# Five chunks of 4, 4, 3, 2 and 3 batches in place of four of 4, attention at other places of the pass, and the last norm with cells of its own

**Profiler page.** The page is one execution under the profiler, slowest core; times in us unless marked ns, Lnnn a source line. Parts: engine busy times, 40 slices in busy tenths (PEclk is TensorE's granted clock), DMA queues, the critical chain, the costliest instruction groups (busy, mean ns, idle before and its releaser), DMA issues.

```text
span 419.6 us, 5448 instructions
## 1 busy us (share of the span) xinstructions
PE 388.0 (92%) x1968; PEld 333.0 (79%) x1968; DVE 255.8 (61%) x727; ACT 145.0 (35%) x312; POOL 121.0 (29%) x159
## 2 busy tenths in 40 slices
PE   3999999999999999979999999999999999988840
PEld 3778898899888998968889989788899888766730
DVE  7958737355585334794675348846734487575863
ACT  3512312221215243322244544223355333054162
POOL 6101030030023500052648100745380002183045
PEclk9999989999999999999999999999999999999985
DMA  8100000300002300601444103434241030106024
GB/s 223 34 2 0 2 0 0 102 1 2 0 0 102 100 2 0 195 7 54 73 125 122 31 27 87 139 80 85 89 126 51 0 107 20 50 5 98 1 75 126
DMA packets 26943, 24.54 MB, mean 58 GB/s; under 512 B 2978, under 2 KB 20260, under 8 KB 26916
## 3 DMA queue, kind: packets, MB, share of 16 engines
q1 hardware_dynamic: 23348, 17.90, 13.7%
q0 software_dynamic: 2752, 6.29, 7.3%
q10 hardware_dynamic: 816, 0.00, 0.1%
HBM read 15.28 MB, written 8.91 MB: 58 GB/s over the span
## 4 chain that ended last, share of the span: by engine, by line
PE 75%; DVE 15%; ACT 4%; POOL 3%; issue 1%; DMA 1%; SPq 0%; DVEq 0%; POOLq 0%; ACTq 0%
PE yps L699 23%; PE left L767 21%; PE left L789 15%; PE att L699 7%; DVE tv L1229 3%; PE att L755 2%; POOL rstd L399 2%; ACT r L534 1%; PE att L796 1%; PE yps L1008 1%; DVE smg L1296 1%; DVE tv L1223 1%; DVE y L1204 1%; DMA r<-in_adj_dram 1%; DVE y2l L1195 1%
## 5 line engine op out<-in xcount | busy, mean ns | idle before, releaser
L699 PE MATMUL yps<-rh,kth 128*128 128x384 f32 x192 | 65.8, 343 | 0.0
L699 PE MATMUL yps<-rl,kth 128*128 128x384 f32 x192 | 64.6, 337 | 0.0
L699 PE MATMUL yps<-rh,ktl 128*128 128x384 f32 x192 | 64.6, 336 | 0.0
L1195 DVE TENSOR_TENSOR y2l<-yps,y2h 128x256 fp32r<-128x256 f32 x32 | 13.5, 423 | 52.0 <-ACT y L550 51.8
L1187 DVE TENSOR_TENSOR ktl<-left,kth 128x512 fp32r<-128x512 f32 x32 | 22.1, 689 | 36.6 <-ACT kth L527 36.6
L385 POOL CAST xh<-xraw 128x512 fp32r<-128x512 f32 x15 | 9.8, 652 | 112.7 <-DMA xraw<-in_x_dram 90.4
L549 ACT ACTIVATE y2h<-yps 128x256 fp32r<-128x256 f32 x32 | 12.3, 384 | 73.4 <-PE yps L699 73.2
L699 PEld LDWEIGHTS yps<-rh,kth 128*128 128x128 f32 x192 | 36.4, 190 | 0.7 <-issue 0.2
L699 PEld LDWEIGHTS yps<-rl,kth 128*128 128x128 f32 x192 | 36.4, 189 | 0.5
L699 PEld LDWEIGHTS yps<-rh,ktl 128*128 128x128 f32 x192 | 36.3, 189 | 0.0
L527 ACT ACTIVATE kth<-left 128x512 fp32r<-128x512 f32 x32 | 19.0, 594 | 40.0 <-PE left L767 40.0
(11 more groups left out here) (297 smaller groups left out, 937.7 us busy)
## 6 DMA issues: line engine op xcount, KB each, us to landing
xraw<-in_x_dram SPq DMA_DIRECT2D x16, 256.0 KB, 4.0
x_rows<-y SPq DMA_DIRECT2D x12, 256.0 KB, 2.2
r<-x_rows SPq DMA_DIRECT2D x3, 1024.0 KB, 8.2
out_dram<-r SPq DMA_DIRECT2D x12, 256.0 KB, 2.3
u_rows_d<-tv SPq DMA_DIRECT2D x6, 256.0 KB, 2.1
r<-in_adj_dram SPq DMA_DIRECT2D x4, 256.0 KB, 3.9
out_dram<-xraw SPq DMA_DIRECT2D x4, 256.0 KB, 2.3
r<-u_rows_d,small POOLq DMA_INDIRECT x12, 5.5
```

The source lines that it names most:

```text
L699: mm = pe.matmul(out_ap, l, r, start=(i == 0), stop=(i == len(todo) - 1))
L1195: dve.tensor_tensor(y2l[:, rows, cols], ps[:, :, 2 * D:3 * D], y2h[:, rows, cols].bitcast(F32), ALU.subtract)
```

**Timings so far.**

| | us |
|---|---|
| median of 3 runs (lowest to highest) | 421.94 (420.91 to 422.14) |
| the profiled execution / its span | 421.42 / 419.6 |
| busy: TensorE | 388.0 (92% of the span) |
| busy: VectorE | 255.8 (61%) |
| busy: ScalarE | 145.0 (35%) |
| busy: GpSimd | 121.0 (29%) |

**Task.**

```
x: (16 batches, 512 nodes, 128) float32;  adj: (512, 512);  256 edges src -> dst among nodes
# layer 1: eight Euler steps h <- h + dt*(alph*0.5*(adj@h - h) + h@w_eff - h + x0), h0 = x @ fc_w.T + fc_b
x = layernorm(x + euler8(x))
# layer 2: graph attention over the 256 edges, 4 heads
Xq, Xv = x @ W_lin.T, x @ W_val.T
e = sum(leaky_relu(Xq[src] + Xq[dst]) * a) + log(adj[src, dst] + 1e-8)
attn = softmax of e over the edges of one src
x = layernorm(x + segment_sum(attn * Xv[dst], src) @ W_out.T)
```

**Change tried.** The chunks hold 4, 4, 3, 2 and 3 batches, and all offsets and widths follow from `SIZE`. In the passes the attention of the chunk before is placed anew: the head product (`attention`) stands ahead of the last `rights` in passes of four batches, and between `s_tile`s in passes of three; that of chunk 2 is put off from pass 3 to pass 4, the output projections (`u_tile`) of chunks 1 and 3 to the following pass or the tail. The last chunk's second norm has statistics, mean, variance and scale in the cells that the first norm used (`ln_slot`), and the wait of GpSimd and VectorE for the norm of the chunk before is gone. In the tail the previous chunk's norm is placed before the last chunk's value weighting, not after it. The 23 filling matmuls of the tail read `pick` in place of `y2h`. The deferred statements of ScalarE and VectorE follow the same order as TensorE's (left out below).

```
+    SIZE = (4, 4, 3, 2, 3)
+    CHUNKS = len(SIZE)
+    B0 = tuple(sum(SIZE[:c]) for c in range(CHUNKS + 1))
+    PAIR0 = tuple(sum((n + 1) // 2 for n in SIZE[:c]) for c in range(CHUNKS + 1))
...
+    LEFT0 = tuple(2 * B0[c] + 2 * NT * c for c in range(CHUNKS + 1))
...
+        def src_rows(t):
+            return sl[:, ET + t, :].bitcast(F32)
...
+        def slot(c, b):
+            return (B0[c] + b) % 2
+
+        def s_job(c):
+            return 2 * SIZE[c]
+
+        def out_job(c):
+            return 2 * SIZE[c] + NT
+
+        def pair(cc, p):
+            return slice(2 * p, min(2 * p + 2, SIZE[cc]))
+
+        def pairs(cc):
+            return range((SIZE[cc] + 1) // 2)
+
+        def width(cc):
+            return SIZE[cc] * D
+
+        def ln_slot(k, cc):
+            return 0 if cc == CHUNKS - 1 else k
...
+        def u_bank(cc, t):
+            return att[t] if cc in (0, CHUNKS - 1) else yps[:, 2 + t, :]
+
+        def weighted_bank(cc, p):
+            return att[p] if cc != 2 else yps[:, p, :]
...
             for c in range(1, CHUNKS):
+                if c == 3:
+                    store_u(c - 2)
                 store_x1(c - 1)
+                if c == 4:
+                    store_u(c - 2)
+                if c + 1 < CHUNKS:
+                    reload_x(c + 1)
                 if c >= 2:
                     store(c - 2)
-                if c + 1 < CHUNKS:
-                    reload_x(c + 1)
                 prefill(c - 1)
-                store_u(c - 1)
+                if c == 1:
+                    store_u(0)
+            store_u(CHUNKS - 2)
             store(CHUNKS - 2)
...
+                    rsqrt(0, c - 1, 0, 2)
+                    if c in (2, 3):
+                        gather_z(c - 2, range(0, 1))
+                    rsqrt(0, c - 1, 2, 2)
+                    if c in (2, 3):
+                        gather_z(c - 2, range(1, 3))
+                    if c == 4:
+                        av_split(c - 2)
+                    if c != 4 and SIZE[c] > 2:
+                        split_x(c, 2)
                     gather_ends(c - 1)
+                    if c in (2, 3):
+                        gather_z(c - 2, range(3, NT))
+                    if c == 4:
+                        split_x(c, 2)
+                        gather_z(c - 2, range(NT))
                     if c >= 2:
                         rsqrt(1, c - 2, 0, 2)
                         rsqrt(1, c - 2, 2, 2)
-                split_x(c, 3)
+                if SIZE[c] > 3:
+                    split_x(c, 3)
                 if c + 1 < CHUNKS:
                     pool.wait_ge(x_loaded, 16 * NT * (c + 2))
                     split_x(c + 1, 0)
                     split_x(c + 1, 1)
-                if attend:
-                    for p in range(2):
-                        pool.wait_ge(av_hi, 2 * (c - 1) + p + 1)
-                        pool.tensor_tensor(avl[:, 2 * p:2 * p + 2, :], vv[:, 2 * p:2 * p + 2, :],
-                                           avh[:, 2 * p:2 * p + 2, :].bitcast(F32), ALU.subtract).then_inc(av_lo, 1)
+                if c in (1, 2, 4):
+                    av_split(c - 1)
...
-                pool.wait_ge(ln_done[1], NT * cc)
...
+                i = ln_slot(k, cc)
                 act.wait_ge(ln_shift[k], NT * cc + t + 1)
-                for b in range(CB):
+                for b in range(SIZE[cc]):
                     cols = slice(b * D, (b + 1) * D)
                     ins = act.activation(tiles[:, t, cols], (tiles[:, t, cols] if bank is None else bank[:, cols]), ACT.Identity,
-                                         bias=shift[:, k, t, b:b + 1], scale=rstd[:, k, t, b:b + 1])
+                                         bias=shift[:, i, t, b:b + 1], scale=rstd[:, i, t, b:b + 1])
                 ins.then_inc(ln_done[k], 1)
...
+                    for i, (l, r) in enumerate(passes(p3h[:, m, cols], p3l[:, m, cols], zh[:, m, 0:width(c)], zl[:, m, 0:width(c)])):
+                        mm = pe.matmul(ps[:, 0:width(c)], l, r, start=(m == 0 and i == 0), stop=(m == NT - 1 and i == 2))
...
+                n, prev = SIZE[c], c - 1
+                m = SIZE[prev]
+                out_tile(prev, 0)
+                out_tile(prev, 1)
+                out_tile(prev, 2)
+                if c == 3:
+                    u_tile(c - 2, 0)
+                    u_tile(c - 2, 1)
+                pe.wait_ge(x_loaded, 16 * NT * (c + 1))
+                if c == 1:
+                    pe.wait_ge(bias_copied, 1)
+                elif c == 2:
+                    pe.wait_ge(u_copied, ET * (c - 1))
+                elif c == 3:
+                    pe.wait_ge(v_weighted, PAIR0[c - 1])
+                else:
+                    pe.wait_ge(sm_step, SM * (c - 2) + 1)
+                    pe.wait_ge(v_copied, PAIR0[c - 1])
+                turn_x(c, 0)
+                out_tile(prev, 3)
+                turn_x(c, 1)
+                baby(c, 0, 1, p1h, p1l)
+                if c == 4:
+                    attention(c - 2, weighted_bank(c - 2, 0), weighted_bank(c - 2, 1))
+                baby(c, 0, 2, p2h, p2l)
+                baby(c, 1, 1, p1h, p1l)
+                if c == 4:
+                    u_tile(c - 2, 0)
+                    u_tile(c - 2, 1)
+                baby(c, 1, 2, p2h, p2l)
+                if c == 4:
+                    pe.wait_ge(v_weighted, PAIR0[c - 1])
+                rights(c, 0, 0)
+                if c >= 3:
+                    pe.wait_ge(u_copied, ET * (c - 1))
+                rights(c, 0, 1)
+                if n > 2:
+                    pe.wait_ge(xt_free, B0[c] + 2)
+                    turn_x(c, 2)
+                    baby(c, 2, 1, p1h, p1l)
+                else:
+                    rights(c, 1, 0)
+                turn_ends(prev, 0)
+                pe.wait_ge(xt_free, B0[c] + min(n, 3))
+                turn_ends(prev, 1)
+                if n > 2:
+                    baby(c, 2, 2, p2h, p2l)
+                else:
+                    rights(c, 1, 1)
+                lin(prev, 0, gh, gl, att)
+                if n > 2:
+                    rights(c, 1, 0)
+                else:
+                    s_tile(c, 0)
+                if m > 2:
+                    pe.wait_ge(q_leaky, PAIR0[prev] + 1)
+                    turn_ends(prev, 2)
+                if m > 3:
+                    pe.wait_ge(v_copied, PAIR0[prev] + 1)
+                    turn_ends(prev, 3)
+                if n > 2:
+                    rights(c, 1, 1)
+                else:
+                    s_tile(c, 1)
+                if m > 2:
+                    pe.wait_ge(v_copied, PAIR0[prev] + 1)
+                    lin(prev, 1, gh, gl, att)
+                if n == 4:
+                    baby(c, 3, 1, p1h, p1l)
+                    scores(prev, att[0])
+                    pe.wait_ge(v_copied, PAIR0[c])
+                    turn_x(c, 3)
+                    baby(c, 3, 2, p2h, p2l)
+                    rights(c, 2, 0)
+                    rights(c, 2, 1)
+                    pe.wait_ge(xt_free, B0[c + 1])
+                    attention(prev, *att)
+                    rights(c, 3, 0)
+                    rights(c, 3, 1)
+                    s_tile(c, 0)
+                    s_tile(c, 1)
+                    u_tile(prev, 0)
+                    u_tile(prev, 1)
+                    s_tile(c, 2)
+                    s_tile(c, 3)
+                elif n == 3 and m > 2:
+                    rights(c, 2, 0)
+                    scores(prev, att[0])
+                    rights(c, 2, 1)
+                    s_tile(c, 0)
+                    s_tile(c, 1)
+                    s_tile(c, 2)
+                    attention(prev, *att)
+                    s_tile(c, 3)
+                elif n == 3:
+                    scores(prev, att[0])
+                    rights(c, 2, 0)
+                    rights(c, 2, 1)
+                    s_tile(c, 0)
+                    attention(prev, *att)
+                    s_tile(c, 1)
+                    s_tile(c, 2)
+                    s_tile(c, 3)
+                else:
+                    s_tile(c, 2)
+                    scores(prev, att[0])
+                    s_tile(c, 3)
...
+                out_tile(cc, 0)
+                u_tile(cc - 1, 0)
+                u_tile(cc - 1, 1)
+                for t in range(1, NT):
                     out_tile(cc, t)
...
+                z_stats(cc - 1, 0)
+                z_stats(cc - 1, 1)
+                moments(1, cc - 1, 0, 2)
+                for b in range(SIZE[cc]):
                     gather_lo(cc, b, yps[:, b, :], *((gh[:, b, :], gl[:, b, :]) if b < 2 else (kth[:, 0, b - 2, :], ktl[:, 0, b - 2, :])))
                 leaky(cc, 0, att[0])
                 leaky(cc, 1, left[0])
                 softmax_max(cc, yps[:, 0, 0:E])
                 softmax_sum(cc)
-                for p in range(2):
+                z_stats(cc - 1, 2)
+                z_stats(cc - 1, 3)
+                for p in pairs(cc):
```

(229 more changed lines are left out.)

589 lines of the change are left out of this document (252 added, 337 removed).

**Predicted.** TensorE was taken to bound the kernel up to about 403 us, then a serial tail of small operations. 5.5 + 3 + 3 - 1 - 3 = 7.5 us off 421.9 gave 414.5 us, range 409 to 420 us.

**Outcome.** Slower: a run takes 7.0% more time than it did.

The changed kernel took 452.24 us (median of 4 runs, 450.23 to 452.51) against 422.04 us before (4 runs, 420.91 to 424.00): a ratio of 1.0698, 95% interval 1.0669 to 1.0728.

What follows compares the result with a forecast made beforehand.

Steps and rivals of the forecast that it cites:

- The last norm with cells of its own takes 5.5 us off the end: Tail: with its own cells GpSimd begins the last norm at about 403.3 us, not 408.78 us; about 5.5 us gained.
- The placement of attention gives back most of 3.4 us of waits: Attention's head products: placed behind more independent matmuls, most of TensorE's 3.4 us wait before them goes; 3 us gained.
- The tail has a quarter less to do, 3 us: Tail: three batches, not four, mean a quarter fewer gathers and narrower copies and splits; an estimated 3 us gained.
- Narrower long products cost 1 us: Each chunk's 96 long matmuls: with narrower columns they take 89 us, not 88; about 1 us lost.
- One more pair of boundaries and of small products costs 3 us: Fifth chunk: one more pair of score and value products and of boundaries with less matmul time; 3 us lost.
- The way to the other side: Two-batch pass too short, last pass waiting on tail work: some 10 us, ending at 424 us; slower had chance 0.08.

**Why the prediction of 414.5 us was wrong.**

The main cause of the 30 us (a forecast of 7.5 us less, a measured 30.2 us more): in the new order of the passes and of the tail, ScalarE, VectorE and GpSimd do a second norm that nobody waits for yet ahead of operands that TensorE waits for. With that norm moved behind them in passes 2 and 3, put back to its old place in the tail, and one half-tile put ahead of it in pass 4, and the chunks left at 4, 4, 3, 2 and 3, the kernel took 427.3 us and not 452.2. The first move alone was worth 9.8 us (442.4 us), the second alone 13.1 us (439.2 us). About five sixths of the loss are shown in this way; what remains hangs on the five chunks and is only in part accounted for below.

- "The last norm with cells of its own takes 5.5 us off the end." Right in kind, too large: the cells (the places for a norm's statistics and scale) alone, in the kernel of four equal chunks, gave 418.5 us against 421.7, 3.2 us. The estimate had the last norm start at 403.3 us, 1 us after its first tile was complete, and did not see that GpSimd still had the previous chunk's scale to work out, until 404.94 us (its power took 1.69 us per pair of tiles). In the changed kernel the end is indeed close behind TensorE's last product (about 9.6 us, against 16 us before), but the price was paid ahead of it: the previous chunk's norm had been placed before the last chunk's ends and values, which made two waits of 6.5 and 6.2 us.
- "The placement of attention gives back most of 3.4 us of waits." Nearly right by itself: the waits before the head products fell to 1.0 us, and one of 0.4 us came in the tail, so 2.0 us were gained and not 3.
- "The tail has a quarter less to do, 3 us." The way was right, and hidden: the tail took 63.0 us instead of 61.0 us, but 50.4 us once the previous chunk's norm was put back, 10.6 us less than before. The forecast of cells and narrower tail together was 8.5 us; as the cells gave 3.2 us in the other kernel, some 7 us are left for the tail by difference, so that the sum came out near by two errors of opposite sign.
- "Narrower long products cost 1 us." Right: 256 columns follow in 0.12 us as estimated. With the measured pitches it is 96 x (2 x 0.227 + 2 x 0.1735 + 0.12) = 88.4 us against 96 x 4 x 0.227 = 87.2 us in all, namely 3.8 us more in the passes and 2.6 us less in the tail, where the last `out_tile`s have 384 columns.
- "One more pair of boundaries and of small products costs 3 us." This is the step that failed. It priced the fifth chunk by what it adds and took the passes to stay bound by TensorE. TensorE's waits in the passes went from 3.7 to 20.2 us. The mean granted clock, 1.00 in the passes before, was 5%, 3% and 7% lower in passes 2, 3 and 4, which is up to 0.05 x 73.3 + 0.03 x 51.8 + 0.07 x 68.5 = 10 us. That makes up to 26.5 of the passes' 30.2 us, and narrower long products (below) about 4 us. In the best order tried (427.3 us) the passes still took 17.0 us more than with four equal chunks: 8.9 us of waits (12.6 against 3.7), up to 1.9 us of clock in pass 4, and some 6 us by difference for the products. Of these the long ones are 4 us: with 48 matmuls for each chunk's `s_tile` or `out_tile` it is 48 x (3 x 0.227 + 3 x 0.1735 + 2 x 0.12) = 69 us in the passes against 48 x 6 x 0.227 = 65 us. So the term of 3 us stood for some 26 us in the kernel as built, and for some 13 us in the best order tried. Whether another order would take away the rest of the waits wasn't tried.
- The way to the other side that the prediction named, at a price of 10 us and an end at 424 us, was a pass of two batches too short for what hangs on it, and a last pass that waits for the previous chunk's store, prefill and gather in the tail; VectorE's 61% of busy time was the argument against it. Both places were right (passes 2 to 4 lost, and one of the tail's two long waits stood behind that gather), the price was too low, and the argument was not sound: VectorE was idle 42% of the slower kernel, and TensorE waited 32 us for its results, since what counted was what stood ahead of the wanted result in each queue. The Trainium skill (TensorE: Matmul & The Clock Gate, Architectural detail) has ScalarE's and VectorE's queues as "strict FIFO"; the traces agree, with VectorE idle 8.74 us before one split in pass 2, behind a copy that ScalarE had placed after a norm.
- The clock was left out altogether. With 28 idle matmuls put into each of two of the long waits (5.99 and 6.16 us) and nothing else changed, the kernel took 447.2 us (446.2 to 448.7) instead of 452.2: those two waits cost 5 us more than they lasted.

**What to carry to other kernels.**

Before you move work of an off-path stage in a pass, list for each in-order engine what stands between the moved piece and the next operand of the bounding engine, and what the moved piece itself waits for: a share of busy time says nothing on this. Put deferred work behind the copies and splits of the running tile, unless another engine's queue holds something urgent behind it, as GpSimd's did here. Price TensorE's long waits above their length: two of 6 us cost 5 us extra in this kernel. A shorter last chunk shortens the tail (here by about 10 us with the cells), but the fifth chunk made the passes longer (by 17 us even in the best order tried), so both sides have to be counted. Test such parts one by one: the cells alone took the kernel of four equal chunks to 418.5 us, which is faster than any order of the five chunks tried here.

**What the runs showed of the hardware.**

The pitch of these products follows the columns down to 256: 0.227 us for 512, 0.1735 us for 384 and 0.12 us for 256, at the full clock; at half clock 512 columns took 0.43 us, 384 took 0.32 us and 256 took 0.21 us. The wait of 5.99 us in pass 2 was followed by the half clock, and so were waits of 2.30, 2.87 and 4.32 us in passes 3 and 4. In the kernel before a wait of the same 2.30 us, also between products at full pitch, was not: in these traces the length of one wait alone does not say what the clock does. The two waits of 2.30 us, after (384 columns follow in 0.32 us) and before (256 columns follow in 0.12 us):

```profile
303.66 0.69 PE L910 MATMUL att<-ident,tv 128*128 128x128 f32 x2 [2.30 <-DVE tv L1435]
...
305.75 0.52 PE L811 MATMUL yps<-rl,kth 128*128 128x384 f32 x1
306.07 0.52 PE L811 MATMUL yps<-rh,ktl 128*128 128x384 f32 x1
```

```profile
180.71 0.36 PE L699 MATMUL att<-attn_h,headrow 128*128 128x256 f32 x1 [2.30 <-issue]
180.90 0.28 PE L699 MATMUL att<-attn_l,headrow 128*128 128x256 f32 x1
181.02 0.29 PE L699 MATMUL att<-attn_h,headrow 128*128 128x256 f32 x1
```

Matmuls of no use during the wait kept the full clock and made a kernel with 56 more matmuls faster by 5 us.
